# A graph-attention and mixture-of-experts kernel: order of the first loads, place of the inverses, and the router stretch

### What is the reference?

```python
def gnn(h, adj, W, a):                      # h: 16 x 512 x 128, adj: 16 x 512 x 512
    Wh = jnp.einsum('bni,oi->bno', h, W)
    si, sj = Wh @ a[0, :128], Wh @ a[0, 128:]
    e = jax.nn.leaky_relu(si[:, :, None] + sj[:, None, :], negative_slope=0.2)
    attention = jax.nn.softmax(jnp.where(adj > 0, e, -9e15), axis=-1)
    return jax.nn.elu(jnp.einsum('bij,bjo->bio', attention, Wh))

def ffn(x, Wr, br, W1, b1, W2, b2, gamma, beta):     # 8 experts, 128 -> 256 -> 128, top 2 of each batch
    logits = jnp.mean(x, axis=1) @ Wr + br
    routing_weights = jax.nn.softmax(logits, axis=-1)
    expected_loads = routing_weights.sum(axis=0) * (N / B)
    scale = jnp.where(expected_loads > capacity, capacity / expected_loads, 1.0)
    routing_weights = jax.nn.softmax(routing_weights * scale, axis=-1)
    ...
    top_w, top_i = jax.lax.top_k(rw_tok, 2)
    top_w = jax.nn.softmax(top_w, axis=-1)
    h = jax.nn.gelu(jnp.einsum('nd,edf->enf', xf, W1) + b1[:, None, :], approximate=False)
    y = jnp.einsum('enf,efd->end', h, W2) + b2[:, None, :]
    ...
    return layer_norm(out + x, gamma, beta)

x = x + gnn(layernorm(x), adj, W, a)
x = x + ffn(layernorm(x), Wr, br, W1, b1, W2, b2, gamma, beta)
```

### What does the change do?

Three things are changed. In the head, SyncE waits for the first adj before it issues the loads of x 2, x 3, w1 and x 4, and GpSimd issues the second adj only after the first inverse deviations; filler matmuls in the head are fewer. In attention, the reciprocal of the row sums is issued ahead of the logits of tile 0, apart from the multiplication. In the router, the negated logits and their maximum come from one instruction, the first batch's weights of its first expert are copied in two halves by GpSimd and those of its second expert by a DMA instead of ScalarE, the low part of the first batch's tokens is made in two halves, `select_b1` stands ahead of the first hidden part, ScalarE splits batch 0 earlier, and filler matmuls stand at more places.

```diff
--- before.py
+++ after.py
@@ -220,11 +220,12 @@
         s_rdve = sem("router_vector")
         s_ract = sem("router_scalar")
         s_idx = sem("top_idx_ready")
+        s_br = sem("router_bias_times_tokens")
         s_b2_row = sem("b2_rows_ready")
         s_b2_out = sem("b2_rows_spread")
         s_b2mix = sem("b2_mix_loaded")
         s_n2e = sem("norm2_end_chain")
-        s_pick = [sem("first_w1_copied0"), sem("first_w1_copied1")]
+        s_pick = sem("first_w1_copied")
         s_x1b = sem("x1b_ready")
         s_x2end = [sem("x2_third_last_tiles"), sem("x2_second_last_tiles"), sem("x2_last_tiles")]
         s_sums = sem("last_token_sums")
@@ -235,6 +236,7 @@
         s_w2r = [sem("w2_loaded0"), sem("w2_loaded1")]
         s_hi = sem("x2t_high_part_ready")
         s_x2lo = sem("x2t_low_part_ready")
+        s_x2lo_first = sem("first_x2t_low_halves_ready")
         s_hid_ps = sem("hidden_in_psum")
         s_hid = sem("hidden_ready")
         s_w2 = sem("w2_scaled")
@@ -282,11 +284,12 @@
         LEAD, LAG = 10, 5
         END = B - 2
         DIRECT = 8
-        WARM_HEAD = (17, 2, 13, 4, 14)
+        WARM_HEAD = (17, 2, 5, 4, 10)
         KEPT = B - 3
         V = 0
         NORM_LAG = 5
-        WARM = 6
+        WARM = (2, 2, 4)
+        BETWEEN = ((0, 0, 0, 0), (2, 1, 1, 1), (2, 0, 1, 0))
 
         def past(half, b, k):
             return not isinstance(half, int) or b >= k
@@ -336,6 +339,7 @@
             sp.dma_start(a_dst_src[:, 0:1], gnn_a[0:1, D:2 * D].rearrange("a d -> d a")).then_inc(s_gw, 16)
             load_direct(0)
             load_direct(1)
+            sp.wait_ge(s_adj[0], 16)
             load_direct(2)
             load_direct(3)
             sp.dma_start(w1_parts[:, :, 1, :].bitcast(F32), w1.rearrange("e p f -> p e f")).then_inc(s_w1raw, 16)
@@ -365,11 +369,11 @@
             load_small()
             pipeline(sp, step, 2, LAST, LEAD + FIRST - 2, LAG)
 
-            def load_w1(b):
+            def load_w1(b, picks=range(TOP_K)):
                 par = b % 2
                 if b >= 2:
                     sp.wait_ge(s_hid_ps, KC * (b - 1))
-                for k in range(TOP_K):
+                for k in picks:
                     e = sp.value_load(top_idx[b:b + 1, k:k + 1], min_val=0, max_val=E - 1)
                     sp.dma_start(w1_pair[par][:, k].bitcast(F32), w1_parts[:, e].bitcast(F32)).then_inc(s_w1[par], 16)
 
@@ -386,6 +390,8 @@
             sp.wait_ge(s_x2k[0], 16 * (B // 2 - 1))
             sp.wait_ge(s_x2k[1], 16 * (B // 2 - 2))
             sp.wait_ge(s_idx, 1)
+            sp.wait_ge(s_w1lo, 2)
+            load_w1(0, (1,))
             load_w1(1)
             load_w2(0)
             load_w2(1)
@@ -544,16 +550,18 @@
                     row_shifts(half, n)
 
             load_adj(0, 0)
-            load_adj(0, 1)
             pool.wait_ge(s_mv1, T)
             nc.gpsimd.tensor_scalar(veps2[:], mv2[0][:, :, 1], LN_EPS, 1.0, ALU.add, ALU.mult).then_inc(s_norm, 1)
             pool.wait_ge(s_norm, 1)
             nc.gpsimd.tensor_tensor(rstd12[0][:, 0, :], veps2[:], minus_half[:], ALU.pow).then_inc(s_norm, 6)
+            load_adj(0, 1)
             norms(0, 1)
             row_shifts(0, 0)
             load_adj(0, 2)
             norms(0, 2)
             pipeline(pool, step, 1, LAST, LEAD + FIRST - 1, LAG)
+            pool.wait_ge(s_rw, 64)
+            nc.gpsimd.tensor_scalar(br_sb[:], br_sb[:], float(N), 0.0, ALU.mult, ALU.add).then_inc(s_br, 1)
             norm2_third_last()
             norm2_second_last()
             norm2_last_pair(0)
@@ -565,7 +573,9 @@
             pool.wait_ge(s_idx, 1)
             e = pool.value_load(top_idx[0:1, 0:1], min_val=0, max_val=E - 1)
             pool.wait_ge(s_w1lo, 2)
-            nc.gpsimd.tensor_copy(w1_pair[0][:, 0], w1_parts[:, e]).then_inc(s_pick[0], 1)
+            for c in range(FC):
+                columns = slice(c * P, (c + 1) * P)
+                nc.gpsimd.tensor_copy(w1_pair[0][:, 0, :, columns], w1_parts[:, e, :, columns]).then_inc(s_pick, 1)
 
             def spread_b2(half, n):
 
@@ -691,6 +701,9 @@
                     dve.wait_ge(s_hatt, T * b)
                 dve.wait_ge(s_av, T * b + T)
                 nc.vector.reciprocal(inv_sum[:], av_ps[:, :, D]).then_inc(s_inv, 1)
+
+            def normalize(half, n):
+                b, h, par = batch_at(half, n)
                 if past(half, b, 1):
                     dve.wait_ge(s_hexp, b)
                     dve.wait_ge(s_x1, 2 * b - 1)
@@ -768,10 +781,12 @@
                     stats1(half, n + 3)
                 if in_range(half, n + 1):
                     make_mask(half, n + 1)
+                if in_range(half, n - 1, B - 2):
+                    invert_sums(half, n - 1)
                 if in_range(half, n):
                     logits(half, n, 0)
                 if in_range(half, n - 1, B - 2):
-                    invert_sums(half, n - 1)
+                    normalize(half, n - 1)
                 if in_range(half, n):
                     logits(half, n, 1)
                 if in_range(half, n):
@@ -792,11 +807,11 @@
             for t in range(T):
                 masked_max(0, 0, t)
             stats1(0, 2)
+            logits(0, 0, 0)
             make_mask(0, 1)
-            logits(0, 0, 0)
-            stats1(0, 3)
             logits(0, 0, 1)
             logits(0, 0, 2)
+            stats1(0, 3)
             masked_max(0, 1, 0)
             masked_max(0, 1, 1)
             logits(0, 0, 3)
@@ -853,8 +868,9 @@
             residual_pos(0, B - 3)
             residual_neg(0, B - 3)
             moments2_end(B - 3)
+            invert_sums(0, B - 2)
             logits(0, B - 1, 0)
-            invert_sums(0, B - 2)
+            normalize(0, B - 2)
             logits(0, B - 1, 1)
             logits(0, B - 1, 2)
             residual_pos(0, B - 2)
@@ -872,6 +888,15 @@
             for t in range(T):
                 scale_x2_last(t)
 
+            def split_first_lo(part):
+                columns = slice(part * 2 * P, (part + 1) * 2 * P)
+                if part == 0:
+                    dve.wait_ge(s_hi, 1)
+                nc.vector.tensor_tensor(x2t_lo[0][:, columns], x2t_all[:, 0, columns], x2t_hi[0][:, columns].bitcast(F32),
+                                        ALU.subtract).then_inc(s_x2lo_first, 1)
+
+            split_first_lo(0)
+
 
             rc = [0]
 
@@ -893,12 +918,11 @@
             link(nc.vector.tensor_copy(x2_sum[:, KEPT:B], sum_ps))
             router_steps["summed"] = rc[0]
             dve.wait_ge(s_rps, 1)
-            link(nc.vector.scalar_tensor_tensor(out=r_logit[:], in0=r_ps[0:B, 0:E], scalar=1.0 / N, in1=br_sb[:],
-                                                op0=ALU.mult, op1=ALU.add))
-            link(nc.vector.reduce_max(r_s1[:, 0:1], r_logit[:], AX_X))
-            link(nc.vector.tensor_scalar(r_s1[:, 1:2], r_s1[:, 0:1], -1.0, None, ALU.mult))
+            dve.wait_ge(s_br, 1)
+            link(nc.vector.tensor_tensor_reduce(out=r_logit[:], in0=r_ps[0:B, 0:E], in1=br_sb[:], scale=-1.0 / N, scalar=3e38,
+                                                op0=ALU.add, op1=ALU.min, accum_out=r_s1[:, 1:2]))
             router_steps["shifted"] = rc[0]
-            split_x2t_lo(0, 0)
+            split_first_lo(1)
             dve.wait_ge(s_ract, 1)
             link(nc.vector.reciprocal(r_s1[:, 3:4], r_s1[:, 2:3]))
             link(nc.vector.tensor_scalar(r_weight[:], r_exp[:], r_s1[:, 3:4], None, ALU.mult))
@@ -918,9 +942,6 @@
             for k in range(TOP_K):
                 link(nc.vector.tensor_scalar(onehot[:, k, :], expert_iota[:], top_idxf[:, k:k + 1], None, ALU.is_equal))
             router_steps["onehot"] = rc[0]
-            split_x2t_lo(0, 1)
-
-
             dve.wait_ge(s_ract, 3)
             link(nc.vector.reciprocal(r_s2[:, 3:4], r_s2[:, 2:3]))
             link(nc.vector.tensor_scalar(top_w[:, 0:1], top_exp[:, 1:2], 1.0, r_s2[:, 3:4], ALU.subtract, ALU.mult))
@@ -928,6 +949,7 @@
             dve.wait_ge(s_rps, 3)
             link(nc.vector.tensor_copy(onehot_t[:], r_ps[0:E, 0:TOP_K * B].rearrange("e (k b) -> e b k", k=TOP_K)))
             router_steps["transposed"] = rc[0]
+            split_x2t_lo(0, 1)
             dve.wait_ge(s_ract, 4)
             link(nc.vector.tensor_scalar(top_w[:, 0:1], top_w[:, 1:2], 1.0, None, ALU.add))
             link(nc.vector.reciprocal(top_w[:, 2:3], top_w[:, 0:1]))
@@ -1262,20 +1284,16 @@
             last_normalize(2)
             last_normalize(3)
             last_exp(1)
+            act.wait_ge(s_mask, B)
+            split_hi(0, 0)
             scale_x2_second_last()
             copy_x2t_end(KEPT)
-            act.wait_ge(s_mask, B)
-            split_hi(0, 0)
             split_hi(0, 1)
 
             act.wait_ge(s_rdve, router_steps["shifted"])
-            nc.scalar.activation(r_exp[:], r_logit[:], ACT.Exp, bias=r_s1[:, 1:2],
+            nc.scalar.activation(r_exp[:], r_logit[:], ACT.Exp, scale=-1.0, bias=r_s1[:, 1:2],
```

(31 more changed lines are left out.)

### What did one profiled run look like?

One profiled execution on the slowest core, in us unless ns is written; L12 is line 12 of the kernel. 1 busy time (PEld: TensorE's weight loads), 2 busy tenths in 40 slices (PEclk: granted clock), 3 DMA queues, 4 the chain that ended last, 5 costly groups with the idle time before them and its releaser, 6 DMA issues. The chain is left out here.

```text
span 302.1 us, 7858 instructions
## 1 busy us (share of the span) xinstructions
PE 266.1 (88%) x1961; PEld 237.4 (79%) x1961; DVE 241.6 (80%) x690; ACT 230.8 (76%) x499; POOL 167.1 (55%) x389
## 2 busy tenths in 40 slices
PE   7776978998889888988797698999999999999990
PEld 5566968887788777977796585699999999999980
DVE  4576899999999999999798886556768787678765
ACT  2266678899888988899798883789779888788570
POOL 4387567786668666876845871114443244432473
PEclk9999799999999999999999995899999999999996
DMA  6997432577368556655400000365464654556313
GB/s 102 265 241 121 68 47 62 80 130 155 69 128 176 107 113 162 139 119 147 88 0 37 35 3 17 128 212 151 141 185 152 208 170 161 178 166 196 100 38 104
DMA packets 46926, 37.01 MB, mean 122 GB/s; under 512 B 2832, under 2 KB 41136, under 8 KB 46896
## 3 DMA queue, kind: packets, MB, share of 16 engines
q1 hardware_dynamic: 38032, 27.22, 28.6%
q0 software_dynamic: 8864, 9.45, 20.9%
HBM read 29.57 MB, written 4.20 MB: 112 GB/s over the span
## 5 line engine op out<-in xcount | busy, mean ns | idle before, releaser
L1427 PE MATMUL banks<-whx,prob_t 128*128 128x129 f32 x512 | 64.7, 275 | 0.0
L1427 PEld LDWEIGHTS banks<-whx,prob_t 128*128 128x128 f32 x512 | 60.8, 192 | 0.0
L1411 PE MATMUL banks<-ident,logit 128*128 128x128 f32 x256 | 41.0, 287 | 19.0 <-DVE logit L684 18.3
L684 DVE SCALAR_TENSOR_TENSOR logit<-masked_dst,shift_pos,leaky 128x512 f32<-128x512 f32 x64 | 46.5, 748 | 7.1 <-POOL shift_pos L507 4.6
L1128 ACT ACTIVATE leaky<-masked_dst,shift_neg 128x512 f32<-128x512 f32 x64 | 44.5, 721 | 9.9 <-POOL shift_neg L506 9.7
L1411 PEld LDWEIGHTS banks<-ident,logit 128*128 128x128 f32 x256 | 28.0, 143 | 27.9 <-DVE logit L684 20.6
L1158 ACT ACTIVATE prob_t<-banks 128x512 f32<-128x512 f32 x64 | 37.0, 606 | 10.7 <-PE banks L1411 10.5
L672 DVE CUSTOM_DVE_ANT_0 masked_dst<-mask,banks 128x512 f32<-128x512 bf16 x64 | 42.0, 680 | 1.7 <-PE banks L1388 1.0
L1298 ACT ACTIVATE logit<-logit,nb,rstd 128x128 f32<-128x128 f32 x60 | 24.7, 483 | 15.3 <-POOL nb L601 15.3
L596 POOL TENSOR_SCALAR veps<-mv 128x4 f32<-128x4 f32 x15 | 5.8, 387 | 48.2 <-DVE mv L991 44.9
L1592 PEld LDWEIGHTS banks<-w2s,masked_dst 128*128 128x128 f32 x256 | 29.8, 192 | 0.6
(11 more groups left out here) (171 smaller groups left out, 580.4 us busy)
## 6 DMA issues: line engine op xcount, KB each, us to landing
adj_sb<-in_adj_dram POOLq DMA_DIRECT2D x16, 512.0 KB, 5.8
w_pair<-w_parts SPq DMA_DIRECT2D x30, 256.0 KB, 2.4
x_all<-in_x_dram SPq DMA_DIRECT2D x16, 256.0 KB, 3.3
w2r<-in_L_ffn_W_dram SPq DMA_DIRECT2D x32, 128.0 KB, 2.1
out_dram<-prob_t SPq DMA_DIRECT2D x15, 256.0 KB, 2.3
x_all<-x2s SPq DMA_DIRECT2D x13, 256.0 KB, 2.3
x_rows<-in_x_dram SPq DMA_DIRECT2D x8, 256.0 KB, 2.9
w_parts<-in_L_ffn_W_dram SPq DMA_DIRECT2D x1, 1024.0 KB, 13.5
```

The costliest lines, as they stand in the source:

```text
L684: nc.vector.scalar_tensor_tensor(out=logit[:, t, :], in0=masked_dst[:, t, :], scalar=shift_pos[:, t:t + 1], in1=leaky[:, t, :], op0=ALU.ad ...
L1411: last = nc.tensor.transpose(lt_ps[t % 2][:, c * P:(c + 1) * P], logit[:, t, c * P:(c + 1) * P], ident[:])
L1427: last = nc.tensor.matmul(into[:, 0:D + 1], prob_t[:, t, c * P:(c + 1) * P], whx[par][:, c, 2:WHX], start=(c == 0), stop=(c == T - 1))
```

### How fast was the old version?

| what | value |
|---|---|
| time, median of 3 runs | 305.32 us (304.14 to 306.33) |
| the profiled execution: its time, its span | 303.81 us, 302.1 us |
| busy PE, DVE, ACT, POOL | 266.1, 241.6, 230.8, 167.1 us |
| busy DVE, ACT, POOL in 40 to 90 us (steady attention) | 47.64, 44.37, 36.07 of 50 us |
| granted TensorE clock in 180 to 182, 182 to 190, 190 to 192 us | 0.57, 0.50, 0.87 |
| granted TensorE clock in 192 to 200 us | 1.00 |
| bytes moved by DMA in 0 to 6, 6 to 10, 10 to 15 us | 80, 204, 289 GB/s |
| share of the chain that ended last: PE, DVE | 37%, 3% |

### What was expected?

Three stretches bound differently: head by load waits, attention by VectorE waiting for GpSimd's nb, router by TensorE at half clock. -2.6 - 1.3 - 3.0 = -6.9, less 0.6 for reappearing waits: 305.3 - 6.3 = 299.0 us, range 295.5 to 302.8.

### What happened to the run time?

The edit saved 1.4% of the run time.

The changed kernel took 300.14 us (median of six runs, 298.53 to 301.19) beside 304.74 us for the kernel before; the ratio is 0.9857, with a 95% interval of 0.9815 to 0.9900. That is 4.6 us by the medians, 4.4 us by the ratio, 3.0 to 5.6 us by the interval.

A forecast was written before the change was run, and what follows sets the result against it.

The forecast's parts named there:

- an earlier head: Head: with fewer loads in flight the masked maxima start at about 10.1 instead of 12.66 us, attention about 2.6 us earlier; -2.6.
- inverses apart: Attention: issuing the inverse ahead of an existing wait removes up to 0.4 us per batch of VectorE's row; counted -1.3.
- a shorter router: Router: fused logit and maximum 0.5, halved copy and DMA 0.8, full-clock hidden chunks and fewer interruptions 1.7; -3.0.
- waits that reappear: Whole kernel: 0.6 us of the summed gain of 6.9 us is lost to waits that reappear.
- later loads landing late: Head: adj 1, x 2, x 3 and w1 start later but should land just in time; risk 1 us, not counted.
- The first half: Inverses, steady loop: VectorE waits for GpSimd's nb, so most of the saving turns into more waiting there.
- The second half: Inverses: the move pays only in the last three batches and the first few; -1.3 us.
- That the fillers cost in the token sums what the clock gives back there: Router: added fillers among the token sums cost as much as the clock gives back there, so no net gain there.
- the chain and the clock separate terms: Router: fused logit and maximum about 0.5 us; first hidden chunks at full clock and fewer interruptions about 1.7 us.
- The strongest way to the other side: Head and router fillers leave the clock low, late w1 stalls ScalarE: 308 us; slower by over 1% was given 0.04.

### Why the forecast of 299.0 us came out right, and where its terms were off

The forecast was 299.0 us (295.5 to 302.8), from 305.3, by an earlier head (-2.6 us), inverses apart (-1.3), a shorter router (-3.0) and 0.6 us of waits that reappear. Measured: 300.14 us, 4.6 us less than before by the medians, ratio 0.9857 (0.9815 to 0.9900). The way and the order of size are right, but the forecast gain of 6.3 us lies above the interval of 3.0 to 5.6 us. The gains of the head and of the router were put too high and nothing made up for it; that the time came within 1.1 us of the forecast and inside its range is owed to the width of the range, which reaches down to a gain of 2.5 us.

The main cause is two things. The router brings the first output part 2.2 us nearer to the end of attention (13.00 us against 15.23): 0.5 us of it is the shorter chain of small instructions, and most of the rest goes with TensorE's clock, which fillers now keep at its upper level; with the new router and the fillers of before, whose clock fell, the stretch took 14.10 us. With the router changed alone the kernel took 0.9921 (0.9874 to 0.9968) of the time before, 2.4 us less. And the pipeline starts earlier: some 1.3 to 1.6 us of that last, by the row shifts in the traces; with the head changed alone the ratio was 0.9942 (0.9879 to 1.0005), so that this part is read from the traces and not from the times. One comparison of times supports it: the run of the changed kernel with a mean clock of 0.995 took 298.53 us, and the three with the router changed alone and 0.993 to 0.994 took 300.33 to 300.79, so head and inverses together are worth some 2 us at the same clock (few runs, and measured in different sets).

The parts need not add up to the whole. The kernel before took 304.74 us (six runs) beside the changed kernel, but 302.96 (eleven) and 303.12 (nineteen) beside the single changes. By the ratios the parts are 1.8, 1.4 and 2.4 us, 5.6 together, each known to 1.4 to 1.9 us, and the whole is 4.4.

**The head.** The forecast took the 2.6 us as a shift of everything behind. The start was nearly right: the first adj was there at 9.20 us, where the forecast had 8.5, the maxima started at 10.60 instead of 10.1, and the first row shifts are ready at 14.86 us instead of 17.32, because the second x no longer lands at 11.87 us. That it carries was wrong, and this is the term that was mis-sized. The third x, now queued behind the first adj, holds VectorE up by 2.17 us until 15.27 us, and its statistics had come at 15.08 us before. VectorE works almost without a gap from there on, so only the 1.70 us that it had waited for ScalarE behind that point can be won. With just the two moves of loads the lead was 2.48 us at the first row shifts and 1.25 us at the second; with the whole head it was 2.5 and 1.6. The forecast had named later loads landing late as a risk of 1 us and left it out of the sum; it belonged in it.

**The inverses.** The forecast said that the steady loop waits for GpSimd and gives little back, and that the last three and the first few batches give 1.3 us. The first half held in its result: eight steady batches took 0.4 to 0.9 us less instead of the 1.9 us that eight times 0.24 would be. The engine was another, though: in those batches VectorE's wait for ScalarE's leaky grew from 0.2 to 0.7 us, that for GpSimd's nb from 1.0 to 1.1. And the wait for the inverse, read from one batch, was 0.5 us in eight. Two more small instructions on GpSimd, 0.34 us per batch, lengthened the steady period by 0.17 us, so GpSimd is on the loop, but shares it. The second half did not show: the last two batches took 0.6 to 0.7 us longer, with a stretch at 1.2 GHz in them. Moved alone, the inverses gave a ratio of 0.9955 (0.9893 to 1.0017), 1.4 us with an interval of -0.5 to 3.2, so that the size of 1.3 us stays open; the traces show 0.4 to 0.9 us in the steady batches, where the forecast had next to nothing, and in the first few the low stretches of the clock hide what came.

**The router.** Of the 3.0 us, 2.2 came up to the first output part: 0.14 in the token sums (0.92 to 0.78 us from the last scaled tile to their copy), 0.5 from there to the indices (3.43 to 2.90), as the forecast had it; 0.5 from the indices to the first hidden matmul (2.69 to 2.16), where it had 0.8; 1.0 in the hidden part (8.19 to 7.16), where it had 1.7. Some 0.4 of what lacks there is new waiting: the loads of the second-layer weights stand behind one more load, ScalarE scales them later, and the first output matmul starts 0.62 us behind the last hidden one instead of 0.23. That the fillers cost in the token sums what the clock gives back there was too careful: with the fillers of before the same router needed 1.25 us for them, with its own 0.78. The forecast gave the chain and the clock separate terms, and they are separate: the chain from the token sums to the indices took 3.42 to 3.43 us in all five executions of the old router, all at half clock there, and 2.93 us at half and 2.90 at full clock in the new one. But with the new router and the fillers of before, whose clock stood low for 7.5 us, the whole stretch took 14.10 us, and two kernels with the old router and 7 to 7.5 us of low clock took 14.09 and 14.10: the chain's 0.5 us was lost again, in token sums that start later and in front of the one-hot rows, whose transposes stood 1.2 us behind fillers at half clock. The kernel before had 10.5 us of low clock there and 15.23 us, and two with the old router and 17.5 us of it took 18.34 and 18.39. How long the clock stays low with the old fillers differs between executions of the same router, so part of the 2.2 us depends on which execution was profiled.

**Given back.** 0.6 us, as forecast in size: the copy of the second expert's weights is now a DMA at the head of SyncE's row, all later weight loads move back by one, and TensorE waits 0.31 us for the third batch's weights. From the first output matmul to the end it takes 105.7 us instead of 105.1; the first two output parts start 6.98 us apart instead of 6.35, and behind them nothing differs. The kernel with the new router alone shows the same wait (0.33 us).

**The rest is the clock elsewhere.** In the two profiled executions the lead is 2.5 us at the first row shifts, 2.1 at the last, 1.0 at the end of attention, 3.2 at the first output part and 2.6 at the end. The 1.1 us between the last row shifts and the end of attention went into a stretch at 1.2 GHz from 169.5 to 173 us, that the execution before did not have (four executions without one took 13.29 to 13.31 us there, the four with one 14.40 to 14.74); a like one before, at 30 to 33.5 us, had cost it 0.9 us, read against the kernel with only the router changed, which had no low stretch in attention. The forecast had no term for such stretches. The changed kernel's execution had four in attention, the one with only the router changed none; by the mean clocks of their six runs, 0.971 to 0.995 and 0.987 to 0.994, the changed kernel has more of them. Whether the change brings them or chance is open. They come and go from execution to execution of the same program: the six runs of the changed kernel have mean clocks of 0.971 to 0.995 and lie in that order, from 301.19 down to 298.53 us. "TensorE: Matmul & The Clock Gate" of the Trainium skill says in its section "What's actually happening" that a gate passes half or all of the clock pulses by how busy TensorE has recently been; the two levels in the rows, 0.50 and 1.00, agree, and so does the router, which keeps 1.00 when fillers stand between its short matmuls. In attention the busy time alone does not tell which way it goes: TensorE was busy for 2.89 of the 5 us from 25 to 30 us both in the kernel before, whose clock fell at 30 us, and with only the router changed, whose clock stayed at 1.00.

The strongest way to the other side, a clock left low in head and router (308 us), did not come in the router, where the fillers did what they are for. A low stretch in the head did come, at 15.5 to 19.5 us, and cost nothing that shows; low stretches in attention came too, but in the kernel before as well. Nor did the late load of w1 stall ScalarE ahead of its first exponentials, which started at 19.64 us instead of 20.47.

### What carries over to other kernels?

Follow a gain at the start of a pipeline to the next item that the same engine waits for: holding later loads back for the first ones pays only up to the point where the first of the later ones is needed, here the third x at 15.3 us. Before shortening a chain of small steps between two dense stages, look at the granted clock beside it; here 7.5 us at half clock went with 1.1 us more up to the next dense stage in the new router, and in the old one 17.5 us with 4.3 us more than 7. The saved instructions gave 0.5 us at half clock already, and there later token sums and fillers in front of the next step took it back: what a shorter chain saves must be followed to the next thing that its result waits behind. When a copy becomes a DMA, count what stands behind it in the same queue.

### What did the runs show of the hardware that was not expected?

- Low stretches of the clock of 3.5 to 4 us turn up in attention in most profiled executions, at other places in each (30 to 33.5 us before; 15.5 to 19.5, 39.5 to 43.5, 149 to 152.5 and 169.5 to 173 us after); one execution, with the router alone changed, had none. In the 5 us ahead of those four TensorE was busy for 2.28 us (10.5 to 15.5), 2.57 (34.5 to 39.5), 3.43 (144 to 149) and 2.98 (164.5 to 169.5). Where it can be read, against the execution without any, a stretch cost 0.5 to 1.4 us; the one at 15.5 to 19.5 us cost nothing that shows (the first two row shifts lie 11.60 us apart, and 11.64 with the head alone changed and no such stretch).
- The low stretch in the router had lengths of 7, 7.5, 10.5 and 17.5 us in kernels whose router had the old fillers, and TensorE's rows show it busy without a gap for the last 12 us of the longest. It held 17.5 us in a kernel whose router is that of the one with 10.5. In the kernel before, TensorE's row had no gap longer than 0.57 us in the 5 us before this fall (1.43 of 2 us busy from 178 to 180 us).
- The profiled executions of the full change and of the inverses moved alone had a low stretch between 149 and 155 us, and their last two row shifts took 20.01 and 19.89 us; none of the six without the move had one, and theirs took 19.27 to 19.29 us. Whether the move brings it is open: it is one execution of each.
- Hidden matmuls of 512 columns start 0.43 us apart at 0.50 and 0.23 us apart at 1.00. The Trainium skill, "TensorE: Matmul & The Clock Gate", section "Wait — 56ns, not 53.3ns?", states 426.7 and 215.7 ns; the lower level agrees, and at the upper one the rows here are 0.01 us slower.
